# Four-tap convolution sums in PSUM: moved from the second turn bank into the unused half of the bank of the rows' products

## The diff under test

The taps are summed in the last 256 columns of bank 5, beside the rows' products, and no longer in bank 4; two channel tiles have room there, and the two of a step take them. VectorE now waits, ahead of the taps of a step, until ScalarE has read the products of two pairs back from the bank (`s_y`), so that nothing else writes or reads the bank while the taps are summed. TensorE's wait for the taps no longer stands between the logits and the turns but behind the turns, the turned value and the early single job, just ahead of `times_rows`, which writes bank 5.

```diff
+        TAP = psum[:, 5, C:2 * C]
...
-            def taps(t, tiles):
+            def taps(t, tiles, now):
 
                 if tiles[0] == 0:
                     dve.wait_ge(v_pad, t + 1)
                     if t >= 1:
                         dve.wait_ge(v_dts, t)
+                dve.wait_ge(s_y, count(now[0], now[2]))
                 made = TAPS * (DT * t + tiles[0])
                 for k in range(TAPS):
                     for j, d in enumerate(tiles):
-                        part = TP[1][:, d * P:(d + 1) * P].rearrange("p (s l) -> p s l", l=L)
+                        part = TAP[:, d % 2 * P:(d % 2 + 1) * P].rearrange("p (s l) -> p s l", l=L)
...
-                        taps(t, tiles)
+                        taps(t, tiles, back(b, slot, hp, 2))
...
@@ before_turns (TensorE)
-                for r in (3, 4):
-                    t = pair_at(g, r)
-                    if t is not None:
-                        pe.wait_ge(v_tap, TAPS * (DT * t + 2 * r - 4))
...
@@ step (TensorE), behind the turns and the early job
+                for r in (3, 4):
+                    t = pair_at(HP * b + hp, r)
+                    if t is not None:
+                        pe.wait_ge(v_tap, TAPS * (DT * t + 2 * r - 4))
                 if p2:
                     times_rows(p2)
```

## What the kernel has to compute

```python
def reference(x, ctx_1024, ...):
    x = x + xattn(ctx_1024, _layernorm(x), ...)    # softmax(q k) v, 8 batches, 16 heads of 64
    x = x + ssm(_layernorm(x), ...)
    x = x + ffn(_layernorm(x), ...)                # 8 experts, gathered rows, scatter-add
    return x

# in ssm, the part that the change touches:
xc, z = jnp.split(xn @ W_in, 2, axis=-1)
x_pad = jnp.pad(xc, ((0, 0), (D_CONV - 1, 0), (0, 0)))
xc = sum((x_pad[:, k:k + Lln, :] * conv_w[:, k] for k in range(D_CONV))) + conv_b    # D_CONV = 4
xc = jax.nn.silu(xc)
```

## Where the time went without the edit

| | |
|---|---|
| median of 3 runs | 781.95 us (781.87 to 783.81) |
| profiled execution, its own time | 782.4 us |
| profiled execution, span | 780.5 us |
| TensorE busy | 732.4 us, 94% |
| VectorE busy | 520.5 us, 67% |
| ScalarE busy | 406.2 us, 52% |
| GpSimd busy | 396.5 us, 51% |
| mean granted clock of TensorE | 0.976 |

### One profiled run, no edit

One profiled execution on the slowest core, in us unless ns is written; L12 is line 12 of the kernel. 1 busy time (PEld: TensorE's weight loads), 2 busy tenths in 40 slices (PEclk: granted clock), 3 DMA queues, 4 the chain that ended last, 5 costly groups with the idle time before them and its releaser, 6 DMA issues.

```text
span 780.5 us, 14388 instructions
## 1 busy us (share of the span) xinstructions
PE 732.4 (94%) x5435; PEld 676.8 (87%) x5435; DVE 520.5 (67%) x1117; ACT 406.2 (52%) x1081; POOL 396.5 (51%) x354
## 2 busy tenths in 40 slices
PE   4999999999999999999999999999999679989996
PEld 3789999999989999999989899999999657548885
DVE  5785566557574776888778679976798787850102
ACT  3335545545355566655566556556657344735331
POOL 5418016202610299658747986687397778640000
PEclk9999999999999999999999999999999985999998
DMA  8723100021002200310211021000100109403800
GB/s 302 259 87 88 62 23 3 1 62 25 1 1 62 53 14 1 102 26 15 68 35 27 14 69 52 14 15 2 31 18 22 31 22 319 154 0 114 288 32 29
DMA packets 51417, 49.60 MB, mean 64 GB/s; under 512 B 19524, under 2 KB 46352, under 8 KB 50320
## 3 DMA queue, kind: packets, MB, share of 16 engines
q1 hardware_dynamic: 51344, 48.64, 20.5%
HBM read 44.10 MB, written 4.52 MB: 62 GB/s over the span
## 4 chain that ended last, share of the span: by engine, by line
PE 64%; POOL 13%; DVE 9%; issue 8%; ACT 3%; DMA 2%; SPq 0%; POOLq 0%; DVEq 0%; ACTq 0%
PE psum L1707 16%; PE psum L1672 16%; PE psum L1688 5%; PE psum L2115 4%; PE psum L2105 3%; POOL work L627 3%; POOL y_sum L640 3%; PE psum L1643 3%; POOL work L634 2%; PE psum L1650 2%; PE psum L1738 2%; PE psum L1624 1%; DMA ctx_nat<-in_ctx_dram 1%; PE psum L1980 1%; PE psum L1722 1%
## 5 line engine op out<-in xcount | busy, mean ns | idle before, releaser
L1333 ACT ACTIVATE pt_hi<-psum 128x512 fp32r<-128x512 f32 (+1 forms) x192 | 87.3, 489 | 204.7 <-PE psum L1688 148.1
L1707 PE MATMUL psum<-kvn_hi,pt_hi 128*128 128x256 f32 x512 | 150.7, 294 | 0.7 <-DVE pt_hi L887 0.7
L1707 PE MATMUL psum<-kvn_hi,pt_lo 128*128 128x256 f32 x512 | 144.8, 283 | 0.0
L1707 PE MATMUL psum<-kvn_lo,pt_hi 128*128 128x256 f32 x512 | 144.8, 283 | 0.0
L1707 PEld LDWEIGHTS psum<-kvn_hi,pt_hi 128*128 128x128 f32 x512 | 97.8, 191 | 1.2 <-DVE pt_hi L887 1.0
L1030 DVE TENSOR_REDUCE rowmax<-psum 128x1 f32<-128x728 f32 x64 | 58.5, 915 | 60.3 <-PE psum L1672 59.9
L1707 PEld LDWEIGHTS psum<-kvn_lo,pt_hi 128*128 128x128 f32 x512 | 97.9, 191 | 0.2
L1707 PEld LDWEIGHTS psum<-kvn_hi,pt_lo 128*128 128x128 f32 x512 | 97.7, 191 | 0.0
L1672 PE MATMUL psum<-kvt_hi,qk_hi 128*128 128x364 f32 (+1 forms) x384 | 90.5, 344 | 0.1
L890 DVE TENSOR_TENSOR pt_lo<-psum,pt_hi 128x512 fp32r<-128x512 f32 x128 | 82.0, 682 | 8.9 <-ACT pt_hi L1333 8.8
L1672 PE MATMUL psum<-kvt_hi,qk_lo 128*128 128x364 f32 (+1 forms) x384 | 84.5, 328 | 0.0
(11 more groups left out here) (247 smaller groups left out, 1564.0 us busy)
## 6 DMA issues: line engine op xcount, KB each, us to landing
w<-in_L_ffn_W_dram SPq DMA_DIRECT2D x16, 1024.0 KB, 8.5
ctx_nat<-in_ctx_dram SPq DMA_DIRECT2D x8, 1024.0 KB, 5.0
bc<-dbc_keep SPq DMA_DIRECT2D x48, 128.0 KB, 4.5
q_cur<-q_keep SPq DMA_DIRECT2D x14, 128.0 KB, 3.0
q_keep<-q_t SPq DMA_DIRECT2D x1, 1536.0 KB, 5.9
wk_nat<-in_L_xattn_Wkv_dram SPq DMA_DIRECT2D x1, 1024.0 KB, 8.1
wq_sb<-in_L_xattn_Wq_dram SPq DMA_DIRECT2D x1, 1024.0 KB, 12.4
wv<-in_L_xattn_Wkv_dram SPq DMA_DIRECT2D x1, 1024.0 KB, 14.5
```

The source lines that it names most:

```text
L1333: act.activation(pt_hi[u][:, t0:t1, :], where[:, 0:(t1 - t0) * P].rearrange("p (t m) -> p t m", m=P), ACT.Copy)\
L1707: pe.matmul(PV, w[u][:, j, :], x_[slot][:, j, :], start=(j == 0 and w is pt_hi and x_ is kvn_hi), stop=False)
```

## On the chip

The kernel needs nearly the same time, 0.47% less.

The changed kernel takes 778.78 us (median of 6 runs, 777.97 to 780.56) against 782.06 us for the kernel before (6 runs, 781.4 to 784.07). The ratio is 0.9953, with a 95% interval of 0.9937 to 0.9968: 3.3 us faster. (The ratios in this document are estimated from all runs of both kernels and are not quotients of the medians.) The profiled execution took 780.56 us, with a span of 778.8 us at a mean granted clock of 0.976.

What follows compares the result with a forecast made beforehand. TensorE was taken to set the pace, idle only behind the logits in steps with taps; 6 x 0.60 = 3.6 us off 781.95 us gave 778.4 us. Predicted was 778.5 us, between 777.0 and 781.3 us.

Steps and rivals of the forecast that it cites:

- The main cause: Behind the logits TensorE stands still until VectorE's last tap is done, 0.60 us six times, 3.6 us in all.
- the moved wait is empty: Ahead of the rows' products: without the old wait they would come at 222.85 us, 0.96 us after the taps.
- VectorE's new wait for y_n is empty: Ahead of the taps: ScalarE's y_n ends at 219.36 us, the taps start at 219.63 us anyway, 0.27 us later.
- The feared other side: Late y_n delays taps, maxima, exponentials, then TensorE: six times 0.5 us, 785 us; slower by over 0.3% had chance 0.05.
- the size of one gap: TensorE's idle time between logits and turns: 0.60 us saved at each of six places, 3.6 us in all.
- that nothing is lost behind the places: Next logits wait for the step's last exponential; its 2.47 us reserve holds against TensorE running 0.60 us ahead.
- the second place gain as the first does: Second place of each pair gains like the first, since what its taps wait for moves with TensorE.
- a loss near the end: Near the attention's end, the chain of waits through GpSimd's work on the states may lose up to 3 us.

## Looking back

### Why the prediction held, and which of its terms were off

The forecast was 778.5 us, a gain of 3.6 us less a small allowance; the kernel took 778.78 us, 3.3 us less than before, a ratio of 0.9953 (0.9937 to 0.9968). In what follows a place is a step with taps, where TensorE had stood still: each of three token tiles has two, the first with channel tiles 0 and 1 and the second, one step later, with channel tiles 2 and 3. y_n is what ScalarE makes of the rows' products once in every step, so the distance of two y_n is the length of a step.

The main cause is the one that was forecast: TensorE stood still behind the logits until VectorE had summed the convolution taps in the bank that the turns write next, and now does the turns and the turned value in that time. With the taps in the new bank but the wait put back ahead of the turns, the kernel took 783.01 us (ratio to the kernel before 1.0015, 1.0 to 1.003), and the wait was there again, 0.6 us at six places. So the new bank by itself gives nothing; it allows the later wait. Two terms of the sum were wrong, and that the total came out near is luck: they nearly cancelled.

**Held: the moved wait is empty.** The forecast had the rows' products reach the bank 0.96 us after the taps. Measured at the first place: 0.75 us after them, the taps ending at 222.46 us and the products starting at 223.21 us. The difference is the gap's size, the first term below.

**Held: VectorE's new wait for y_n is empty.** It was forecast with 0.27 us to spare, and measured so, 219.93 against 220.20 us. The feared other side, a y_n that comes late and delays taps and maxima, did not come about: y_n is ready at 219.93 us, before VectorE has done its operation ahead of the taps, which ends at 220.28 us.

The Trainium skill, "PSUM — Partial Sum Buffer", section "PSUM bank collisions raise a hardware error", asks for semaphores between two engines by bank and not by address, even where they touch disjoint columns. By that rule both waits around bank 5 are needed. No run here took one away; what the traces show is that they cost nothing.

**Off: the size of one gap.** The forecast took 0.60 us, the idle time that the profile shows ahead of the turns. Each place gave 0.82 us. The distance of two y_n falls from 9.73 to 8.91 us at the first place, and it does so whether the second place is changed too or not. The rest is in the spans of matmuls that overlap when the stream is unbroken. A group of three logit matmuls started every 0.50 us and is shown as 0.66 us long. In the kernel before the last group started at 220.69 us,

```profile
220.69 0.66 PE L1672 MATMUL psum<-kvt_hi,qk_lo 128*128 128x364 f32 x3
```

and the turns at 221.95 us, 1.26 us later; now it is 221.26 and 221.76 us, 0.50 us. That is 0.76 us, and the eight turns take 1.03 us and no longer 1.09 us: 0.82 us together. The Trainium skill, "TensorE: Matmul & The Clock Gate", section "Step-by-step: what each phase is for", says the same of the mechanism: the drain of one matmul overlaps the fill of the next in a stream, and a matmul on its own can't hide it. The trace agrees: 0.16 us of each gap are this overlap of 0.66 us spans that start every 0.50 us. The other 0.06 us are in the eight turns, and no run here shows why.

**Off: that nothing is lost behind the places.** The forecast looked at one later wait, that of the next logits for the exponentials, and took its reserve of 2.47 us as enough; it was (the logits started at 227.60 us, 1.89 us after the last exponential). It also had the second place gain as the first does, and it did. It missed a nearer wait. Behind the second place of each tile an in-projection writes bank 7 and waits until VectorE has read the turned context there and made `kvt_lo` of it; this split comes behind taps, maxima, exponentials and ScalarE's copy. Counted from the y_n ahead of both places, TensorE reaches the in-projection 1.64 us earlier than in the kernel before, but the split ends only 1.06 us earlier, and its reserve was 0.07 us (0.13 us from its end to the in-projection, of which 0.06 us pass even where TensorE waits for it). So TensorE stands there for 0.51 us, and the in-projection, with the stream broken ahead of it, takes 2.05 us and no longer 1.98 us. Together that is the 0.59 us given back, within rounding. Three runs bear this out. With the wait moved at the first place alone 0.82 us are gained for each tile and nothing is given back (780.47 us, ratio 0.9982, 0.997 to 0.9993); with the second alone 0.82 us are gained and 0.59 us given back (781.74 us, ratio 0.9998, 0.9983 to 1.0012: nearly no gain). With two of the four taps at the second place cut to one column in each sequence, which leaves them out of the output, the maxima started 0.42 us sooner behind the turns, the payback fell by 0.41 to 0.18 us, and the kernel took 777.24 us.

The corrected sum is 6 x 0.82 - 3 x 0.59 = 3.15 us, beside 3.25 us in the traces up to the 62nd y_n and 3.28 us between the medians; the 0.1 us between sum and traces is spread over the other steps, none of which differs by more than 0.02 us. The forecast's 6 x 0.60 = 3.6 us was near because 6 x 0.22 = 1.3 us too little stood against 1.8 us of payback left out.

**Open: a loss near the end.** Up to 3 us were allowed for GpSimd's work on the states in the last stretch. The gain of the medians, 3.28 us, is as large as the 3.25 us at the 62nd y_n, so the times show no such loss; but its interval runs from about 2.5 to 4.9 us and leaves room for a loss of up to about 0.75 us. The profiled execution of the changed kernel does show one of 1.03 us, where an operation of VectorE runs against one of GpSimd; the last section has it. With one trace of each kernel it stays open how often that happens.

### What to carry to other kernels

When a wait of the pace-setting engine is removed, follow the engine's next waits one by one, and write down how long each releaser had been done and how much of the lead it gains too. What is given back is the engine's lead less the releaser's and less that reserve (here 1.64 less 1.06 less 0.07 us, at a bank shared with a single job). A gap in a stream of matmuls can be worth more than its idle row, here 0.82 us where 0.60 us were shown: compare the starts of the last matmul before it and the first behind it with the pitch of an unbroken stream. When times vary by more than the effect, compare a landmark that recurs in every step: its distances agreed to 0.02 us here between traces, wherever the edits did nothing, while the medians of ten runs had intervals of 1.8 to 2.3 us.

### What the runs showed of the hardware

Single executions of one kernel differ by 2 us and more, with the same program (the kernel before: 780.07 to 784.13 us in 25 runs). One operation that differs between the traces is VectorE's comparison behind the attention, which makes `pick`, and on whose end the last tile's taps hang. There is one trace of each kernel, so that it also varies between executions of one kernel is likely but not shown. In the changed kernel's trace (timeline, VectorE and GpSimd) it takes 2.22 us:

```profile
631.32 1.29 POOL L628 TENSOR_TENSOR work<-dtx,bc 128x512 f32<-128x512 f32 x1 [0.85 <-DMA bc<-dbc_keep]
631.47 2.22 DVE L1022 TENSOR_TENSOR pick<-iota_f,slot_of 128x1024 fp32r<-128x1024 f32 x1
```

and in the kernel before 1.19 us:

```profile
634.36 1.19 DVE L1020 TENSOR_TENSOR pick<-iota_f,slot_of 128x1024 fp32r<-128x1024 f32 x1
635.48 1.35 DVE L1142 TENSOR_SCALAR conv<-psum,convw,dvec 128x128 f32<-128x128 f32 x4
635.59 1.27 POOL L627 TENSOR_TENSOR work<-dtx,bc 128x512 f32<-128x512 f32 x1 [2.23 <-DMA bc<-dbc_keep]
```

and in the kernel with two taps shortened:

```profile
630.46 1.19 DVE L1023 TENSOR_TENSOR pick<-iota_f,slot_of 128x1024 fp32r<-128x1024 f32 x1
630.63 2.15 POOL L628 TENSOR_TENSOR work<-dtx,bc 128x512 f32<-128x512 f32 x1 [1.17 <-DMA bc<-dbc_keep]
```

In the first trace GpSimd's product, released by a DMA, started 0.15 us before the comparison, and the comparison took 1.03 us longer; in the second the DMA landed so late that GpSimd started only when the comparison was done. In the third the comparison started first and took its 1.19 us, and GpSimd's product, 0.17 us behind it, took 2.15 us: the one that started first kept its length, and the other was longer by about 1 us. The Trainium skill, "SBUF — State Buffer", section "SBUF: two separate sides", tells of a port pair that VectorE and GpSimd share and that one holds for a whole instruction while the other blocks; the numbers fit it, but no run here varied it alone. TensorE felt it: its wait for the last tile's `xc`, which is made from these taps, is 1.9 us in the changed kernel's trace and 0.5 us in that of the kernel before.

```profile
PE psum L1775 <- ACT xc L1501: 1.9, 1, 1.9
```

The two profiled spans differ by only 1.7 us, where the traces differ by 3.25 us from the first to the 62nd y_n. The longer comparison accounts for 1.03 us of this, and 0.58 us arose before the first y_n, which came at 54.78 us and not at 54.20 us.
